# Softmax denominators: seven of 31 chunk sums of each group move from TensorE to GpSimd

## The edit

Of the odd batches' second chunks, those of batches 1 to 13 of a group, seven in all, are summed by GpSimd into a new float32 tile `acg`, with six adds, the first of which takes two chunks. VectorE adds the second chunk of batch 15 itself, and at the group's end adds `acg` to `acc`, one add more than before. The bf16 halves `dhi` and `dlo` now lie in the memory of `acg`, so that GpSimd's first add of a group waits for the matmuls that read the halves of the group before. These matmuls alone fill bank 5. ScalarE waits for GpSimd's add where it overwrites a chunk that GpSimd reads, and the weight transfers of the attention stage are issued between the adds.

```diff
@@ -95,16 +95,20 @@
 C_BANKS = [0, 2, 6, 4]
 
 
-def _on_pe(b, u):
-
-    return u == 1 and b % 2 == 1 and b % 16 != 1
+def _on_pool(b, u):
+
+    return u == 1 and b % 2 == 1 and b % 16 != 15
 
 
 def _adds(b):
 
-    per = [1 if c == 0 else 2 - _on_pe(c, 1) for c in range(16)]
-    return sum(per) * (b // 16) + sum(per[:b % 16 + 1])
-
+    per = [1 if c == 0 else 2 - _on_pool(c, 1) for c in range(16)]
+    return (sum(per) + 1) * (b // 16) + sum(per[:b % 16 + 1]) + (b % 16 == 15)
+
+
+def _pool_adds(b):
+
+    return 6 * (b // 16) + sum(_on_pool(c, 1) for c in range(2, b % 16 + 1))
 
 
 _NC_CACHE = {}
@@ -185,9 +189,9 @@
     avs = sbB("avs", (128, TW), F32)
     rec = sbB("rec", (128, TW), F32)
     acc = sbB("acc", (128, 2 * TW), F32)
-    dhi = sbB("dhi", (128, 2 * TW), BF16)
-    dlo = sbB("dlo", (128, 2 * TW), BF16)
+    acg = sbB("acg", (128, 2 * TW), F32)
     esB.close()
+    dhi, dlo = acg[:, 0:TW].bitcast(BF16), acg[:, TW:2 * TW].bitcast(BF16)
 
     esC = ExitStack()
     sbC = lambda n, s, d: esC.enter_context(nc.sbuf_tensor(n, list(s), d))
...
@@ -345,25 +349,19 @@
                     r = 64 * hh
                     mm = t.matmul(bank(4)[r:r + 64, :], vv[:, r:r + 64], ptab[:, o + TW * hh:o + TW * (hh + 1)],
                                   start=first, stop=last, tile_position=(0, r), skip_group_check=True)
-                if _on_pe(b, u):
-                    if cc == 3 and b > 16:
-                        t.wait_ge(ve_rec, b // 16)
-                    for hh in range(2):
-                        r = 64 * hh
-                        mm = t.matmul(bank(5)[r:r + 64, :], ones_bf[:, 0:64],
-                                      ptab[:, o + TW * hh:o + TW * (hh + 1)],
-                                      start=cc == 3, stop=False, tile_position=(0, r), skip_group_check=True)
             mm.then_inc(pe_av, 1)
 
         def denominators(m):
 
             t.wait_ge(ve_hi, m + 1)
             t.wait_ge(ve_lo, m + 1)
+            if m > 0:
+                t.wait_ge(ve_rec, m)
             for part in (dhi, dlo):
                 for hh in range(2):
                     r = 64 * hh
                     mm = t.matmul(bank(5)[r:r + 64, :], ones_bf[:, 0:64], part[:, TW * hh:TW * (hh + 1)],
-                                  start=False, stop=part is dlo, tile_position=(0, r), skip_group_check=True)
+                                  start=part is dhi, stop=part is dlo, tile_position=(0, r), skip_group_check=True)
             mm.then_inc(pe_den, 1)
 
         def ffn_in(x, lo, hi):
@@ -543,7 +541,7 @@
             n = _adds(b - 1) if b > 0 else 0
             for u in range(2):
                 o = 2048 * (b % NPT) + 1024 * u
-                if _on_pe(b, u) or (b % 16 == 0 and u == 0):
+                if _on_pool(b, u) or (b % 16 == 0 and u == 0):
                     continue
                 v.wait_ge(ac_exp, 2 * b + u + 1)
                 if n > 0:
@@ -557,6 +555,11 @@
                 v.tensor_tensor(acc[:, :], before, ptab[:, o:o + 1024], ALU.add).then_inc(ve_ad, 1)
                 n += 1
 
+        def join(m):
+            v.wait_ge(ve_ad, _adds(16 * m + 15) - 1)
+            v.wait_ge(gp_ad, 6 * (m + 1))
+            v.tensor_tensor(acc[:, :], acc[:, :], acg[:, :], ALU.add).then_inc(ve_ad, 1)
+
         def halves(m):
             v.wait_ge(ve_ad, _adds(16 * m + 15))
             if m > 0:
@@ -589,6 +592,7 @@
             elif x > 0:
                 gated(x // 2 - 1)
             if b % 16 == 0 and b > 0:
+                join(m)
                 halves(m)
                 drain(m)
             if b % 16 == 2 and b > 16:
@@ -596,6 +600,7 @@
             add(b)
             add(b + 1)
         gated(NCHAIN - 1)
+        join(2 * NPAIR - 1)
         halves(2 * NPAIR - 1)
         drain(2 * NPAIR - 1)
         normal(2 * NPAIR - 1)
@@ -686,7 +691,9 @@
                 s.wait_ge(pe_s, 2 * b + u + 1)
                 if b >= NPT:
                     s.wait_ge(pe_av, b - NPT + 1)
-                    s.wait_ge(ve_ad, _adds(b - NPT))
+                    s.wait_ge(ve_ad, _adds(b - NPT) - (b % 16 == 3))
+                    if u == 1 and _on_pool(b - NPT, 1):
+                        s.wait_ge(gp_ad, _pool_adds(b - NPT) + ((b - NPT) % 16 == 1))
                 o = 2048 * (b % NPT) + 1024 * u
                 s.activation(ptab[:, o:o + 1024], ps[:, 1024 * u:1024 * (u + 1)], AF.Exp,
                              bias=negb_sb[:, :], scale=0.125).then_inc(ac_exp, 1)
@@ -775,7 +782,29 @@
             weights(x)
         for tt in range(1, NTT):
             angles(tt)
-        for x in range(RING, len(TILES)):
+        for x in range(RING, NQC + RING):
+            weights(x)
+
+        def add(b):
+            o = 2048 * (b % NPT) + 1024
+            n = _pool_adds(b) - 1
+            g.wait_ge(ac_exp, 2 * b + 2)
+            if n > 0:
+                g.wait_ge(gp_ad, n)
+            if b % 16 == 3 and b > 16:
+                g.wait_ge(ve_ad, _adds(16 * (b // 16) - 1))
+                g.wait_ge(pe_den, b // 16)
+            before = ptab[:, 2048 * ((b - 2) % NPT) + 1024:2048 * ((b - 2) % NPT) + 2048] if b % 16 == 3 else acg[:, :]
+            g.tensor_tensor(acg[:, :], before, ptab[:, o:o + 1024], ALU.add).then_inc(gp_ad, 1)
+
+        for b in range(NBATCH):
+            if _on_pool(b, 1) and b % 16 > 1:
+                add(b)
+            if b % 8 == 5:
+                weights(NQC + 2 * (b // 8) + RING)
+            if b % 8 == 7:
+                weights(NQC + 2 * (b // 8) + 1 + RING)
+        for x in range(FIRST_C + RING, len(TILES)):
             weights(x)
 
     blk = sem_es.enter_context(nc.Block())
```

More of the change, by code:

```diff
@@ L247, in build_nc @@
                                                 sem("ve_at"), sem("ve_o"))
-    ve_ad, ve_hi, ve_lo, pe_den = sem("ve_ad"), sem("ve_hi"), sem("ve_lo"), sem("pe_den")
+    ve_ad, ve_hi, ve_lo, pe_den, gp_ad = sem("ve_ad"), sem("ve_hi"), sem("ve_lo"), sem("pe_den"), sem("gp_ad")
     NPROJ = NTT * NKC + 2 * NQC
```

## The computation

```python
xn = layernorm(x)                                   # x: 2 x 4096 x 2048, float32
Q, K = rope(xn @ Wq.T + bq, xn @ Wk.T + bk)         # 32 query heads, 8 key heads of 64
V = xn @ Wv.T + bv
w = softmax(Q @ K.T / 8)                            # over 4096 keys
attn = (w @ V) @ Wo.T + bo
ffn = (silu(xn @ w_gate.T) * (xn @ w_up.T)) @ w_down.T   # hidden 8192
out = x + attn + ffn
```

## Where the time went without the edit

| | |
|---|---|
| time, median of three runs | 2591.14 us (2589.93 to 2591.51) |
| the profiled execution's own time | 2590.89 us |
| its span, slowest core | 2589.4 us (all cores: 2583.8 to 2589.4) |
| TensorE matmuls, busy | 2491.0 us (96%) |
| VectorE, busy | 1576.6 us (61%) |
| ScalarE, busy | 1384.1 us (53%) |
| GpSimd, busy | 132.9 us (5%) |
| chain that ended last | TensorE 94% |

### Profiler output for the unedited kernel

One profiled execution on the slowest core, in us unless ns is written; L12 is line 12 of the kernel. 1 busy time (PEld: TensorE's weight loads), 2 busy tenths in 40 slices (PEclk: granted clock), 3 DMA queues, 4 the chain that ended last, 5 costly groups with the idle time before them and its releaser, 6 DMA issues.

```text
span 2589.4 us, 40793 instructions; the slowest of 8 cores (2583.8 to 2589.4 us)
## 1 busy us (share of the span) xinstructions
PE 2491.0 (96%) x13536; PEld 1005.2 (39%) x13536; DVE 1576.6 (61%) x1671; ACT 1384.1 (53%) x1476; POOL 132.9 (5%) x252
## 2 busy tenths in 40 slices
PE   0879999999999999999999999999999999999999
PEld 0434444333333333333333333333333444444444
DVE  2355636688888888888888888888888300000000
ACT  2556633477777777777777777777777200000000
POOL 0000000000000000000000000000000000000000
PEclk9989999999999999999999999999999999999999
DMA  7533304322233233223223322332322675555552
GB/s 157 144 124 140 131 18 72 51 50 42 41 62 58 50 57 62 50 42 50 46 53 59 58 42 42 54 52 53 57 50 42 162 156 106 113 107 107 113 106 49
DMA packets 56058, 195.78 MB, mean 76 GB/s; under 512 B 6960, under 2 KB 7088, under 8 KB 51632
## 3 DMA queue, kind: packets, MB, share of 16 engines
q0 software_dynamic: 34688, 126.04, 29.4%
q1 hardware_dynamic: 21168, 67.14, 7.4%
HBM read 298.21 MB, written 16.78 MB: 122 GB/s over the span
## 4 chain that ended last, share of the span: by engine, by line
PE 94%; DMA 3%; ACT 2%; DVE 1%; issue 0%; POOL 0%; DVEq 0%; SPq 0%; ACTq 0%; POOLq 0%
PE ps L378 36%; PE ps L432 21%; PE ps L331 11%; PE ps L346 10%; PE ps L270 8%; PE ps L308 3%; PE ps L353 2%; DMA xs<-x_n 2%; DMA cs<-sin_t 1%; PE ps L262 1%; ACT xb L632 1%; PE ps L365 1%; DVE st_sb L451 1%; PE ps L279 0%; PE ps L284 0%
## 5 line engine op out<-in xcount | busy, mean ns | idle before, releaser
L691 ACT ACTIVATE ptab<-ps,negb_sb 128x1024 bf16<-128x1024 f32 x1024 | 1084.5, 1111 | 341.3 <-PE ps L331 338.1
L557 DVE TENSOR_TENSOR acc<-acc,ptab 128x1024 f32<-128x1024 f32 x736 | 900.9, 1224 | 182.5 <-ACT ptab L691 145.9
L378 PE MATMUL ps<-xn,ring 128*128 128x512 bf16 x4096 | 974.4, 381 | 0.0
L378 PEld LDWEIGHTS ps<-xn,ring 128*128 128x128 bf16 x4096 | 358.9, 98 | 577.9 <-issue 215.8
L611 DVE SCALAR_TENSOR_TENSOR out_sb<-ps,bo_sb,xr_sb 128x512 f32<-128x512 f32 x32 | 22.5, 746 | 520.2 <-PE ps L432 520.2
L331 PE MATMUL ps<-qa,kv 64*128 64x512 bf16 x2048 | 311.8, 382 | 3.0 <-DVE ncol L484 2.2
L346 PE MATMUL ps<-ptab,kv 128*64 128x512 bf16 x2048 | 269.1, 384 | 0.1
L432 PE MATMUL ps<-kv,ring 128*128 128x512 bf16 x1024 | 226.4, 379 | 0.0
L331 PEld LDWEIGHTS ps<-qa,kv 64*128 64x128 bf16 x2048 | 71.2, 93 | 221.9 <-issue 221.9
L346 PEld LDWEIGHTS ps<-ptab,kv 128*64 128x64 bf16 x2048 | 96.8, 109 | 143.0 <-issue 84.2
L432 PEld LDWEIGHTS ps<-kv,ring 128*128 128x128 bf16 x1024 | 100.1, 98 | 121.0 <-issue 0.4
(11 more groups left out here) (77 smaller groups left out, 1458.5 us busy)
## 6 DMA issues: line engine op xcount, KB each, us to landing
xs<-x_n SPq DMA_DIRECT2D x32, 1024.0 KB, 5.0
ring<-wg_t POOLq DMA_DIRECT2D x64, 512.0 KB, 5.1
ring<-wu_t POOLq DMA_DIRECT2D x64, 512.0 KB, 5.5
ring<-wd_t POOLq DMA_DIRECT2D x64, 512.0 KB, 5.1
ring<-wq_t POOLq DMA_DIRECT2D x16, 512.0 KB, 5.2
spill<-gst SPq DMA_DIRECT2D x32, 256.0 KB, 5.4
ring<-wo_t POOLq DMA_DIRECT2D x16, 512.0 KB, 6.6
xr_sb<-xr_t SPq DMA_DIRECT2D x16, 512.0 KB, 7.1
```

The lines of the kernel that those rows point to most:

```text
L378: mm = t.matmul(bank(6 + up), wslot(wi)[:, 128 * dc:128 * (dc + 1)], xn[:, 8192 * th + TW * dc:8192 * th + TW * (dc + 1)], start=(dc == 0) ...
L557: v.tensor_tensor(acc[:, :], before, ptab[:, o:o + 1024], ALU.add).then_inc(ve_ad, 1)
L691: s.activation(ptab[:, o:o + 1024], ps[:, 1024 * u:1024 * (u + 1)], AF.Exp, bias=negb_sb[:, :], scale=0.125).then_inc(ac_exp, 1)
```

## Expected

VectorE was to become the limit in place of TensorE: 41.7 + 14 - 4 = 51.7 us a group against 47.7 us before, a loss of 128 us over 32 groups. Forecast 2715 us, between 2540 and 2800.

## On the chip

Change in run time: +5.4%.

The changed kernel took 2731.11 us, median of four runs (2730.05 to 2732.52), against 2591.14 us before: a ratio of about 1.054, with a 95% interval of 1.053 to 1.0556. In some executions the cores of one die run at a lower granted clock and the time is longer, as in one of the kernel before with 3085.66 us; such executions are left out of all times here. The change made the kernel 140 us slower, 4.4 us for each of the 32 groups, so that a group takes 47.7 + 4.4 = 52.1 us. (A group has 32 chunks; the 31 in the title is a slip.)

A forecast was written before the change was run, and what follows sets the result against it.

The forecast's parts named there:

- Saved on TensorE: Attention stage: removing 448 denominator matmuls, 0.22 us a pair, saves 1.5 us a group, 49 us over 32 groups.
- The extra VectorE add: The join, one more 1.22 us add a group, brings VectorE from 40.5 to 41.7 us, below TensorE's 46.2 us.
- Length of a GpSimd add: Each of GpSimd's six adds a group lasts 2.3 us, the middle of VectorE's 1.22 and 3.35 us; 14 us a group.
- Exclusion, the bet: VectorE and GpSimd adds reading two SBUF tensors exclude each other: 14 us a group in VectorE's queue, less some 4 us.
- The sum: VectorE's group: 41.7 + 14 - 4 = 51.7 us; VectorE becomes the limit and the kernel loses 128 us.
- The prediction's other side: GpSimd's adds do not hold VectorE up or fit its slack; TensorE stays the limit, 2545 us; chance of faster 0.32.

## Afterwards

### Why the prediction was right

The main cause: VectorE's adds and GpSimd's adds, both of two SBUF tensors, exclude each other, and VectorE had too little spare time to bear it: 191 of its 736 adds lasted longer than 1.3 us, and each of these ended 1.08 to 1.09 us after an add of GpSimd, where an add that nothing holds up lasts 1.22 us. Each of the 192 adds of GpSimd cost VectorE 1.45 us on average, 277.8 us in all, and made it the limit of the attention stage. With GpSimd's adds cut to 8 columns and all else of the change in place, the kernel took 2543.1 us in place of 2731.1. With GpSimd writing the same tile twice at each of these places and reading nothing, it took 2542.9 us. With the same adds put beside the old kernel, their result unused, that kernel rose from 2589.0 to 2651.0 us.

Point by point:

- **Saved on TensorE, right.** The prediction took 0.22 us for a pair of denominator matmuls from the lengths of two steps, 49 us in all. With GpSimd's adds cut to 8 columns 46.0 us arrived (2589.0 - 2543.1), and a step of two batches went from 5.94 to 5.73 us. The matmul's own duration of 0.38 us for each of 448, 170 us, would have been far off, since they overlap.
- **The extra VectorE add, right.** The join, one more add a group, was to fit into VectorE's slack: 41.7 us of work in the 46.2 us that TensorE needs for a group. With GpSimd's adds cut to 8 columns TensorE was busy 1000.00 us of 1000 and VectorE 895.56, which is 41.4 us a group.
- **Length of a GpSimd add, right by luck.** No row told how long GpSimd takes. The middle of two durations of VectorE, 2.3 us, happened to meet the mean of 2.37 us (455.6 us over 192), and that mean holds some waiting: the shortest took 2.11 us. The Trainium skill, "GPSIMD Engine Reference", section 3.1, gives 4497 ns for a two-input add of 2048 elements in float32; half of it, an estimate of 2.25 us, lies between the two.
- **Exclusion, the bet, right.** The prediction bet that an add of one engine keeps the other's waiting. It put GpSimd's 14 us a group into VectorE's queue, less a guessed 4 us that fall on its PSUM work or idle time: 10 us. Measured were 8.7 of 14.2 us, so the overlap was 5.5 us: a product that reads PSUM, 0.68 us long, runs beside many of GpSimd's adds, and part of an add of GpSimd is its own waiting. The Trainium skill, "SBUF — State Buffer", section "Who interferes with whom", says that a VectorE instruction with two SBUF inputs contends with a GpSimd instruction that reads SBUF and not with one that only writes; these runs agree, with a mean of 1601 ns for VectorE's add in the kernel where GpSimd reads and 1224 ns in the one where it only writes.
- **The sum, nearly right, by two deviations that cancel.** VectorE was predicted to need 51.7 us a group, all of it busy; the group took 52.1 us. VectorE was busy 0.958 of it, 49.9 us, less than forecast because the hold was 8.7 us and not 10. The other 2.2 us, which the sum left out, are gaps between two instructions of VectorE of which the second needs the first one's result: 0.10 us from add to add, 0.17 us between the join and the split. So 2715 us was forecast and 2731 measured. The prediction's other side, 2545 us if GpSimd's adds held nothing up, is what came out where GpSimd's adds had 8 columns (2543.1 us) and where it only wrote (2542.9 us).

What the prediction did not say is how the loss shows. It is not spread over the steps, which run at 5.73 us through the group. The ring of four batches and the PSUM banks let VectorE fall behind without stopping TensorE; ScalarE did wait for VectorE's adds, 63.8 us in 85 times between 700 and 1700 us. Before the change VectorE made up, between one group end and the next, for the copies, the 3.35 us reciprocal and the split of the sum; held up in each step, it no longer could, and TensorE paid at the end of the group with one wait of 3.85 us. With the denominator matmuls one step later, and the PSUM copy earlier, that wait vanished, another of the same size came ahead of the projections, and the kernel took 2725.2 us: the loss is VectorE's total work, and where TensorE feels it is a matter of the order of waits.

TensorE's clock fell behind that wait, but this adds next to nothing to the time. Between 700 and 1700 us VectorE idled 41.9 us, 40.1 of them in the gaps between dependent instructions, so that waiting for ScalarE or TensorE can have cost it 1.8 us at most, an estimated 3 us over the whole stage. It is VectorE that sets the pace, and it did not wait for the slower matmuls.

### What to carry to other kernels

As this case shows it, an idle engine is free only if its work does not hold up the engine that will be the limit: ask, for each pair of instructions that will run side by side, which of them read SBUF twice. When an engine at 85% of a stage is to be held up, add the hold to its whole round of work (here 41.4 + 8.7 us against 46.2 us for TensorE) and the gaps between dependent instructions (here 2.2 us), and do not judge by the single step, which still had its full pace. Writing by GpSimd was harmless here, and so were VectorE's instructions fed from PSUM: sums of which one operand lies in PSUM are candidates for standing beside GpSimd. Whether a GpSimd instruction that reads one SBUF tensor would hold VectorE up as well was not tried.

### What was not expected of the hardware

The loss fell mostly on one side. VectorE lost 1.45 us for each add of GpSimd, while GpSimd's adds took 2.37 us on average against 2.11 us for the shortest, 0.26 us lost. The cause is the order of work, not a preference of the chip. GpSimd's add starts once its chunk is written and the weight transfer ahead of it is issued; in 158 of 192 cases an add of VectorE was then running, often near its end, and GpSimd's add grew by what was left of it. VectorE's next add in turn found GpSimd early in its own, and waited for most of it. With GpSimd's adds cut to 8 columns it was the other way round: VectorE's adds kept their 1224 ns, and GpSimd's, which take 0.19 us when they meet no add of VectorE, lasted up to 1.22 us.

TensorE's clock fell after the wait at the group's end. By stretch (busy time of TensorE, its weight loads, VectorE, ScalarE and GpSimd, the granted clock, the DMA share, GB/s):

```profile
1217.00:1228.00 11.00, 11.00 (x62) 3.86 (x58) 10.48 (x9) 8.51 (x9) 2.35 (x3) 1.00 0.57 95
1228.00:1232.00 4.00, 0.15 (x4) 0.08 (x4) 3.73 (x5) 2.32 (x3) 0.00 (x0) 0.98 0.00 0
1232.00:1234.00 2.00, 2.00 (x10) 0.93 (x12) 1.90 (x3) 0.00 (x0) 0.00 (x0) 0.50 0.00 0
1234.00:1236.00 2.00, 2.00 (x9) 0.57 (x6) 2.00 (x3) 0.00 (x0) 0.00 (x0) 0.69 0.00 0
1236.00:1239.00 3.00, 3.00 (x16) 1.01 (x14) 2.83 (x2) 2.08 (x2) 0.00 (x0) 1.00 0.00 0
```

TensorE did 0.15 us of work in 4 us, and then had a granted clock of 0.50, the lower level of 1.2 GHz, for the next 2 us, a mean of 0.69 over the 2 us after these, and the full 2.4 GHz again from 1236 us on. Eight value matmuls took 1.95 us there, in place of 1.05 us earlier in the group:

```profile
1205.13 1.05 PE L350 MATMUL ps<-ptab,kv 128*64 128x512 bf16 x8
...
1232.78 1.95 PE L350 MATMUL ps<-ptab,kv 128*64 128x512 bf16 x8
```

The old kernel with GpSimd's adds beside it, where TensorE's waits were 0.6 to 1.1 us at the longest, kept a clock of 1.00.
